# A four-layer graph network kernel: where the multiplied chunks of the last two layers lie, and when their one-hot tiles are made

**Profiler page.** How to read it: one execution, slowest core, us unless ns; L and a number is a source line. 1 busy time by engine, 2 the same in 40 slices (tenths; PEclk the granted TensorE clock), 3 DMA queues, 4 the chain that set the end, 5 groups by cost and what they waited for, 6 DMA issues and landing times. The chain is left out here.

```text
span 2110.3 us, 23002 instructions
## 1 busy us (share of the span) xinstructions
PE 1472.3 (70%) x6831; PEld 1142.4 (54%) x6831; DVE 1570.8 (74%) x2458; ACT 900.5 (43%) x1176; POOL 1348.8 (64%) x1404
## 2 busy tenths in 40 slices
PE   2777777877644666666662299999967428999990
PEld 1555655645543554555551177777745226877770
DVE  6877677767655898898995767777768367999882
ACT  1333333333226666776751144444437213434340
POOL 5777777777627777767773377777700417777754
PEclk9776676666666887787775599999975558999995
DMA  5422222222223554555552244444435313434331
GB/s 127 108 80 75 84 74 82 81 76 81 76 59 108 156 175 154 178 175 179 174 167 89 68 89 93 91 95 96 93 90 182 95 25 75 111 93 106 92 91 37
DMA packets 216424, 220.57 MB, mean 105 GB/s; under 512 B 107182, under 2 KB 170115, under 8 KB 216067
## 3 DMA queue, kind: packets, MB, share of 16 engines
q1 hardware_dynamic: 167555, 147.32, 23.6%
q0 software_dynamic: 45024, 58.36, 12.9%
q10 hardware_dynamic: 3744, 13.63, 1.7%
HBM read 117.72 MB, written 101.46 MB: 104 GB/s over the span
## 5 line engine op out<-in xcount | busy, mean ns | idle before, releaser
L605 POOL DMA_INDIRECT gathered<-table,idx x1272 | 1232.8, 969 | 528.7 <-issue 391.5
L1670 DVE COPY_PREDICATED spare<-spare,psum 64x512 f32<-64x512 uint8 x294 | 216.6, 737 | 145.8 <-ACT spare L1290 106.1
L941 PE MATMUL psum<-rounded 128*128 128x512 f32 x1092 | 266.2, 401 | 23.8 <-DVE rounded L1772 23.8
L941 PEld LDWEIGHTS psum<-rounded 128*128 128x128 f32 x1092 | 206.9, 193 | 66.7 <-issue 24.1
L638 POOL DMA_INDIRECT arena<-scan,rowidx x100 | 102.3, 1023 | 190.4 <-DMA scan<-ea 124.2
L1290 ACT ACTIVATE spare<-psum 64x512 f32<-64x512 f32 x82 | 48.3, 589 | 315.6 <-PE psum L941 315.0
L1092 ACT ACTIVATE arena<-psum 128x1024 f32<-128x1024 f32 x52 | 53.2, 1024 | 235.6 <-PE psum L728 143.7
L742 PE MATMUL psum<-ident,arena 128*128 128x128 f32 x416 | 99.5, 385 | 41.6 <-DVE arena L1522 20.8
L1772 DVE TENSOR_SCALAR_CACHE_REDUCE rounded<-spare,rowcol 128x1024 fp32r<-128x1024 uint16 x105 | 128.3, 1265 | 0.0
L941 PE MATMUL psum<-rounded_keep 128*128 128x512 f32 x480 | 127.4, 414 | 0.0
L1531 DVE TENSOR_TENSOR arena<-gathered,wgt 128x512 f32<-128x512 f32 x52 | 36.2, 696 | 116.6 <-DMA gathered<-table,idx 116.5
(11 more groups left out here) (270 smaller groups left out, 3449.7 us busy)
## 6 DMA issues: line engine op xcount, KB each, us to landing
scan<-arena SPq DMA_DIRECT2D x52, 768.0 KB, 4.0
scan<-ostage SPq DMA_DIRECT2D x130, 256.0 KB, 2.2
gathered<-table,idx POOLq DMA_INDIRECT x1272
d_mlp<-arena ACTq DMA_DIRECT2D x26, 512.0 KB, 2.7
arena<-d_mlp SPq DMA_DIRECT2D x52, 256.0 KB, 4.4
ea<-in_edge_attr SPq DMA_DIRECT2D x104, 128.0 KB
spare<-src_row SPq DMA_DIRECT2D x98, 128.0 KB, 3.4
spare<-src_quarter SPq DMA_DIRECT2D x98, 96.0 KB, 3.1
```

Source lines behind the costliest of these rows:

```text
L605: pool.indirect_dma_start(out=out[:, j, hf, :], out_offset=None, in_=tab[layer], in_offset=bass.IndirectOffsetOnAxis(ap=idx[:, j, hf * NCH ...
L941: last = nc.tensor.matmul(P[:, bank + t, :], parts[layer][n][:, b:b + 2, :].rearrange("p b d -> p (b d)"), tile(layer, m, u)[:, hf * CH:(h ...
L1670: picked = v.copy_predicated(rows[m % 2][halves[hf], :], quarter[m % 2][halves[hf], q - 1, :], P[halves[q % 2], bank + q // 2, :])
```

**Timings so far.**

| | before |
|---|---|
| median of 3 runs (lowest to highest) | 2112.9 us (2112.38 to 2113.97) |
| the profiled execution | 2112.08 us, span 2110.3 us |
| busy: PE, DVE, ACT, POOL | 1472.3, 1570.8, 900.5, 1348.8 us |
| share of the span: PE, DVE, ACT, POOL | 70%, 74%, 43%, 64% |
| gathers of chunks, `L605 POOL` | 1272, mean 969 ns |
| multiplied halves, `L941 PE`, `rounded` | 1092 products, mean 401 ns |
| one-hot tiles by `L1772 DVE` | 105, mean 1265 ns |

**Task.**

```python
h = relu(layernorm(x));  x = x + L0(h, edge_weight, src, dst)   # weighted neighbour mean, linear
h = relu(layernorm(x));  x = x + L1(src, dst, h, edge_attr_3)   # per-channel softmax over the edges
h = relu(layernorm(x));  x = x + L2(h, edge_attr_64, src, dst)
h = relu(layernorm(x));  x = x + L3(h, src, dst)

# L2
msg = mlp(concat([h[src], edge_attr_64]))    # linear, batch norm over all edges, silu
agg = segment_sum(msg, dst) / max(count, 1)
out = mlp(concat([h, agg]))                  # linear, batch norm over all nodes, silu
# L3
out = segment_sum(h[src], dst)
```

**Modification.** In the third layer 19 chunks are multiplied instead of 20, and in the last layer 22 instead of 21. Both lists now begin with chunk 0 and are spread anew. The first one-hot tiles of the third layer are made before the last rows of the second layer are awaited, and those of the last layer before the last rows of the third are awaited; the last layer's second set follows the table split. The loads that these need are issued earlier. In the last layer all three engines now run a multiplied chunk ahead: the first half of the next one comes before the fetched chunks in between and the second half after them. The scans of the third layer wait for the mask of the first four chunks, and only before the fifth for the rest.

```diff
@@ -54,7 +54,7 @@
...
-MULTIPLIED = {1: [7, 13, 19, 26, 32, 38, 45, 51], 2: [c for c in range(NCH) if c % 13 in (1, 3, 6, 8, 11)], 3: [c for c in range(NCH) if c % 5 in (1, 3)]}
+MULTIPLIED = {1: [7, 13, 19, 26, 32, 38, 45, 51], 2: [n * NCH // 19 for n in range(19)], 3: [c for c in range(NCH) if c % 12 in (0, 2, 5, 7, 9)]}
@@ -106,9 +106,9 @@
...
-
-            return {0: 0, 1: 0, 2: NQ, 3: NQ + len(FETCHED[2]) // 4}[layer] * 128 + n * 128
+        def n_gathered(layer, n, slot=0):
+
+            return {0: 0, 1: 0, 2: NQ, 3: NQ + len(FETCHED[2][slot::4])}[layer] * 128 + n * 128
@@ -518,8 +518,6 @@
...
             tail_row(1, 3 * D)
-            node_table(2, "w1a copied", tabs[:, :, 0:D])
-            sp.wait_ge(S("index parts stored"), 32)
@@ -529,11 +527,14 @@
...
+            sp.wait_ge(S("L1 distances made"), len(MULTIPLIED[1]) * NU)
+            sp.wait_ge(S("L1 quarters picked", 1), len(MULTIPLIED[1]))
             for m in range(2):
                 load_rows(2, m)
                 load_quarters(2, m)
             for c in range(2):
                 load_ea(c)
+            node_table(2, "w1a copied", tabs[:, :, 0:D])
             for c in range(NCH):
                 m = MULTIPLIED[2].index(c) if c in MULTIPLIED[2] else None
@@ -544,6 +545,10 @@
...
             load_keep()
+            sp.wait_ge(S("L2 quarters picked", 1), len(MULTIPLIED[2]))
+            for m in range(2):
+                load_rows(3, m)
@@ -553,9 +558,6 @@
...
-            for m in range(2):
-                load_rows(3, m)
-                load_quarters(3, m)
@@ -977,8 +979,6 @@
...
                 multiply(2, m, 0, 4)
-                if m == 0:
-                    l2_chunk(0)
                 l2_chunk(c)
@@ -1044,17 +1044,17 @@
...
             pe.wait_ge(*stage("h3 split"))
+            multiply(3, 0, 0, 0)
+            multiply(3, 0, 1, 2)
             for m, c in enumerate(MULTIPLIED[3]):
-                multiply(3, m, 0, 0)
-                if m == 0:
-                    l3_in(0)
-                for before in range(MULTIPLIED[3][m - 1] if m else 0, c):
-                    l3_out(before // 2, before % 2)
-                multiply(3, m, 1, 2)
+                if m + 1 < len(MULTIPLIED[3]):
+                    multiply(3, m + 1, 0, 0)
                 for other in after(3, m):
                     l3_in(other)
-            for c in range(MULTIPLIED[3][-1], NCH):
-                l3_out(c // 2, c % 2)
+                if m + 1 < len(MULTIPLIED[3]):
+                    multiply(3, m + 1, 1, 2)
+                for done in (c, *after(3, m)):
+                    l3_out(done // 2, done % 2)
@@ -1255,10 +1255,6 @@
...
             nc.scalar.activation(factors, factors, ACT.Exp).then_inc(stage_of("merge factors made"), 1)
-            for part in PARTS:
-                copy_channels(hT, "h2 transposed", "h2T copied", part)
-                copy_nodes(tabs[:, :, 0:D], 4, "w1a made", "w1a copied", part)
-
             def distances_and_onehots(layer, m):
@@ -1282,6 +1278,11 @@
...
+            distances_and_onehots(2, 0)
+            for part in PARTS:
+                copy_channels(hT, "h2 transposed", "h2T copied", part)
+                copy_nodes(tabs[:, :, 0:D], 4, "w1a made", "w1a copied", part)
+
             def first_quarter(layer, m, hf, bank):
                 if hf == 0:
@@ -1307,14 +1308,11 @@
...
-            distances_and_onehots(2, 0)
...
                 first_quarter(2, m, 0, 4)
-                if m == 0:
-                    l2_chunk(0)
                 l2_chunk(c)
@@ -1348,9 +1346,11 @@
...
             l2_body(NIT // 2 - 1, more=False)
+            distances_and_onehots(3, 0)
...
                 copy_channels(agg, "agg2 transposed", "agg2T copied", part)
+            act.wait_ge(S("L3 ACT onehots made"), len(ACT_U[3]))
             act.wait_ge(*stage("z made b"))
@@ -1362,19 +1362,20 @@
...
             act.wait_ge(*stage("z activated b"))
-            distances_and_onehots(3, 0)
-            for m, c in enumerate(MULTIPLIED[3]):
-                if m >= 2:
-                    before = MULTIPLIED[3][m - 2]
-                    act.wait_ge(S("scanned", before % 2), n_scanned(3, before // 2 + 1))
-                first_quarter(3, m, 0, 0)
-                for before in range(MULTIPLIED[3][m - 1] if m else 0, c):
-                    evacuate(3, before // 2, before % 2, 6 + before % 2)
-                if m + 1 < len(MULTIPLIED[3]):
-                    distances_and_onehots(3, m + 1)
-                first_quarter(3, m, 1, 2)
-            for c in range(MULTIPLIED[3][-1], NCH):
-                evacuate(3, c // 2, c % 2, 6 + c % 2)
+            act.wait_ge(*stage("z transposed b"))
+            distances_and_onehots(3, 1)
+            for m, c in enumerate([None] + MULTIPLIED[3]):
+                if m < len(MULTIPLIED[3]):
+                    if m >= 2:
+                        before = MULTIPLIED[3][m - 2]
+                        act.wait_ge(S("scanned", before % 2), n_scanned(3, before // 2 + 1))
+                    first_quarter(3, m, 0, 0)
+                    if 0 < m < len(MULTIPLIED[3]) - 1:
+                        distances_and_onehots(3, m + 1)
+                    first_quarter(3, m, 1, 2)
+                if m:
+                    for done in (c, *after(3, m - 1)):
+                        evacuate(3, done // 2, done % 2, 6 + done % 2)
@@ -1652,7 +1653,7 @@
...
-                upper = (arena[:, 4 * CH:4 * CH + NW] if layer == 1 else agg[:, 0:NW]).rearrange("p (b d) -> p b d", d=D)
+                upper = {1: arena[:, 4 * CH:4 * CH + NW], 2: agg[:, 0:NW], 3: arena[:, HALF - NW:HALF]}[layer].rearrange("p (b d) -> p b d", d=D)
@@ -1753,6 +1764,7 @@
...
+            make_onehots(2, 0, DVE_U[2])
@@ -1786,12 +1788,9 @@
...
             split_table(2, tabs[:, 0:NB, 0:D], "w1a split")
-            make_onehots(2, 0, DVE_U[2])
             for m, c in enumerate(MULTIPLIED[2]):
                 more = m + 1 < len(MULTIPLIED[2])
                 pick(2, m, 0, 4)
-                if m == 0:
-                    edge_stats(0)
                 if more:
@@ -1829,9 +1828,8 @@
...
             step(v.memset(scanb[1][:, CH - 1:CH], 0.0))
-            dve.wait_ge(S("first keep loaded"), 64)
-            dve.wait_ge(S("keep loaded"), 64)
-            with dve.Fori(0, NIT) as i:
+
+            def l2_scans(i):
                 for k in range(2):
@@ -1840,6 +1838,16 @@
...
+            dve.wait_ge(S("first keep loaded"), 64)
+            for i in range(NFIRST // 2):
+                l2_scans(i)
+            dve.wait_ge(S("keep loaded"), 64)
+            with dve.Fori(NFIRST // 2, NIT) as i:
+                l2_scans(i)
+
+            for k in range(2):
+                dve.wait_ge(S("scanned", k), n_scanned(2, NIT))
+            make_onehots(3, 0, DVE_U[3])
             merge_sum(2, invdeg[:, :], "L2 merged")
             dve.wait_ge(*stage("z copied"))
@@ -1873,19 +1881,24 @@
...
-            make_onehots(3, 0, DVE_U[3])
-            l3_scan(0)
+            make_onehots(3, 1, DVE_U[3])
+            pick(3, 0, 0, 0)
+            pick(3, 0, 1, 2)
+            l3_scan(MULTIPLIED[3][0])
             for m, c in enumerate(MULTIPLIED[3]):
-                more = m + 1 < len(MULTIPLIED[3])
-                pick(3, m, 0, 0)
+                following = m + 1 < len(MULTIPLIED[3])
+                more = m + 2 < len(MULTIPLIED[3])
+                if following:
+                    pick(3, m + 1, 0, 0)
                 if more:
-                    make_onehots(3, m + 1, DVE_U[3][:-1])
-                pick(3, m, 1, 2)
-                l3_scan(c)
-                if more:
-                    make_onehots(3, m + 1, DVE_U[3][-1:])
+                    make_onehots(3, m + 2, DVE_U[3][:2])
                 for other in after(3, m):
                     l3_scan(other)
+                if more:
+                    make_onehots(3, m + 2, DVE_U[3][2:])
+                if following:
+                    pick(3, m + 1, 1, 2)
+                    l3_scan(MULTIPLIED[3][m + 1])
```

More of the change, by code:

```diff
@@ L107, in n_chunks @@
             return past(n + before * NIT, each)
-        def n_gathered(layer, n):
-            return {0: 0, 1: 0, 2: NQ, 3: NQ + len(FETCHED[2]) // 4}[layer] * 128 + n * 128
+        def n_gathered(layer, n, slot=0):
+            return {0: 0, 1: 0, 2: NQ, 3: NQ + len(FETCHED[2][slot::4])}[layer] * 128 + n * 128
         def n_same(chunks, c):
@@ L546, in _ @@
             load_keep()
+            sp.wait_ge(S("L2 quarters picked", 1), len(MULTIPLIED[2]))
+            for m in range(2):
+                load_rows(3, m)
+                load_quarters(3, m)
             with sp.Fori(0, NIT // 2) as n:
@@ L1037, in l3_in @@
                 g = FETCHED[3].index(c)
-                pe.wait_ge(S("gathered", g % 4), n_gathered(3, g // 4 + 1))
+                pe.wait_ge(S("gathered", g % 4), n_gathered(3, g // 4 + 1, g % 4))
                 if g >= 2:
@@ L1674, in pick, with make_onehots @@
```

(8 more changed lines are left out.)

**Effect.** Change in run time: -1.4%.

The changed kernel takes 2081.9 us (median of 4 runs, 2080.18 to 2089.18), against 2112.64 us before (median of 4, 2112.25 to 2113.97): 30.7 us less. The ratio is 0.9863, with a 95% interval of 0.9845 to 0.9881. The profiled execution took 2089.18 us, with a span of 2087.4 us.

What follows compares the result with a forecast made beforehand. Three engines run close together: TensorE sets the third layer's end, GpSimd the last layer's pace. Gains of 11 + 4 - 3 + 5 + 8 = 25 us give 2088 us, between 2077 and 2102.

Steps and rivals of the forecast that it cites:

- Last layer, forecast 8 us: Last layer's loop: twelve chunks need about 71 us where they took 73, three engines equal; half given back, 8 us gained.
- VectorE's terms: Last layer, twelve chunks: 25 one-hot tiles, five picks of 4.4 and twelve scans of 1.28, put at 68 us of VectorE.
- the way to the other side: Both layers: in-order waits add 4 us per twelve chunks, some 35 us, giving 2120 us; slower by over 0.2%: chance 0.07.
- The fear that three full engines would hold each other up: Both layers: with all engines full, each in-order wait adds up, some 35 us; slower by over 0.2%: chance 0.07.
- One-hots made during the last rows, forecast 4 us: Third layer's start: first products start with the table split done, some 4 us earlier, as one-hots no longer follow it.
- new waits: Third layer: 3 us of new waits for gathers, set against the 4 us from the earlier first products.
- Third layer, forecast 11 us: Third layer's chunk loop: one multiplied chunk less saves about 11 us of TensorE, which sets the end.
- GpSimd end under TensorE: Third layer: 33 fetched chunks need 330 us of GpSimd from about 1205, still under TensorE's end near 1545.
- Mask waited for in parts, forecast 5 us: Third layer's scans: could start after the first activation near 1569.3 instead of 1574.84, 5 us.

**Why the prediction was right in sum and wrong in its shares.**

The time forecast was 2088 us, from 25 us of gain; 2081.9 us were measured, 30.7 us less than before. Direction and range held. Two of the terms were wrong and largely cancelled.

**The main cause.** The order of the work and the places of the multiplied chunks gave most of the gain, the counts less. With the new order and evenly spread lists but the old counts of 20 and 21, the kernel took 2089.43 us, ratio 0.9876 against 0.9863 for the whole change. Of the 27.4 us between the traces before and after, 11.9 of the last layer's 15.6 and 10.0 of the third layer's 11.5 came that way. The new counts in the old order took 2101.22 us, ratio 0.9935: 9.1 us less in the third layer, 1.9 more in the last. The two do not add up in the third layer, since together they meet a collision told below.

In the last layer two paths bound the loop. One is GpSimd's. It issues gathers without a pause, 313.3 us of them before; TensorE waited 1.43 us for the last one and had chunk 51, the last on the list and a multiplied one, still to multiply, so that 26.1 us lay between the last gather and the tail row. In the new order with 21 chunks and a list that ends at 49, the gathers took 317.3 us and only 10.3 followed. The other path is TensorE's. With 22 multiplied chunks it decides, and there the start counts: in the old order with a list from chunk 1 TensorE stood 8.81 us for the fourth fetched chunk and reached its fifth half 45.5 us after the first gather, and the loop took 341.4 us against 339.5 before. With chunks 0, 2 and 5 multiplied it has products until the gathers have come, the fifth half starts at 29.7, and the loop takes 323.9. Fetching 30 chunks instead of 31 made the loop 3.7 us shorter in the new order and 1.9 longer in the old. Whether the new order or the new end of the list shortened GpSimd's path was not taken apart: no run kept chunk 51 multiplied in the new order.

**Last layer, forecast 8 us, measured 15.6.** GpSimd did set the pace before, as forecast: from 1892 us on TensorE waited 1.3 to 1.5 us for gathers once in every five chunks. What was mis-sized is all that is not pace. The forecast took its 8 us from the steady stretches, 73 us for twelve chunks against 71; those came out as 73.4 and 71.4, but the new counts alone reached 71.6 and gained nothing. It named the start and gave it no term, and it did not look at what followed the last gather. The 8 itself is not half of what it names, for half of GpSimd's 10 us is 5; 2 us for every twelve of 52 chunks are 8.7. (Of its other sums, VectorE's terms add up to 69 us, not 68, and the way to the other side to 2123 us, not 2120.) The fear that three full engines would hold each other up did not come true: TensorE is busy 69.32 of 71.30 us.

**One-hots made during the last rows, forecast 4 us in the third layer.** The gap between the end of the split and the first product closed from 4.0 to 0.9 us, but the first twelve products then took 4.69 us instead of 4.06, and the first half ended 2.5 us earlier, not 4. At the old counts the layer's last products came 3.1 us earlier after the first gather, where 4 less 3 for new waits were forecast. In the last layer, making the one-hots late again cost 2.5 us in the loop.

**Third layer, forecast 11 us for one multiplied chunk less.** This is the term that failed in the changed kernel. In the new order, going from 20 to 19 shortened the stretch from first gather to first scan by 1.5 us, from 359.8 to 358.3; with the mask's load held back until the gathers had landed, it was 348.1, 11.7 less. So the price of 11 was right, and a collision took nearly all of it. One fetched chunk more makes the gathers end later, one multiplied chunk less frees the mask's space sooner, and the 3.4 MB load of the mask is issued just before the last gather (1541.37 and 1542.92; at the old counts the last gather was out 20.7 us before the load). That gather lands 12.14 us after its issue begins instead of 2.38, and TensorE stood 10.71 us for it. With the load held back the kernel took 2077.34 us, ratio 0.983 against 0.9863, and TensorE waited only 0.98 us for gathers in this layer, where 3 were allowed. The forecast had GpSimd end under TensorE and took that as safe; it had not asked what else would be on the DMA engines at that moment.

**Mask waited for in parts, forecast 5 us, measured nothing in the changed kernel.** With the whole mask waited for again the ratio was 0.9861 against 0.9863. In that run the mask had landed at 1552.8, and the first scan started at 1558.17, when its input was activated. The 5 us themselves came: from the last product to the first scan there are 7.2 us less than before (10.6 instead of 17.8). In the changed kernel the early load suffices for that, issued 13.7 us before TensorE summed the last fetched chunk (1541.4 and 1555.1), where before it was 0.7 us (1555.3 and 1555.9). At the old counts the load comes only 2.9 us before that sum and the stretch is still 10.9 us: the first scan starts at 1564.09 and the mask has landed at 1568.2, so there the parts did let the scans start earlier. With the load held back it is the same, the first four scans from 1553.2 and the mask at 1560.05. Neither kernel was run with a single wait, so what the parts are worth there is not shown.

In sum the two loops gave 27.1 us of the forecast 25, but as 11.5 and 15.6 where 17 and 8 stood. The medians differ by 30.7 us. The other 3 us or so are within what the unchanged stages vary by from one execution to another (the first gather of the third layer came between 1200.9 and 1209.5 us), so they are not put down to the change. That the sum came out near the forecast is luck in part: the last layer's 15.6 for 8 made up for the 10 us that the late gather took.

**What to carry to other kernels.**

When two engines produce the items of one in-order loop, write down each engine's path from end to end, with its start and with what follows its last item, before comparing the pace. Put items of the engine that can begin at once at the start, so densely that the other's first items have come when they are wanted, and let no long item lie behind the last one of the engine that makes no pause. A different split of the work pays only after that, and its worth can be nil without it. When a loop gets shorter, list what its end now meets: a bulk load that used to start after the last small transfer can start before it, and the small one then waits behind it.

**What the runs showed of the hardware.**

A gather of 128 rows of 256 bytes, issued 1.5 us after a load of 3.4 MB by another queue had begun to be issued, landed 12.14 us after the start of its issue; with nothing large in flight it took 2.38 us. The load itself landed 17 to 20 us after the start of its last issue. The Trainium skill, in "DMA: Bandwidth & Descriptors", section "Queues, rings and completion order", states that each DMA engine takes its queues in turn, but drains a whole packet of one before it turns to the next. That a small gather on a queue of its own is still held for most of the large load agrees with it if the mask's packets are long, and the trace records them so: 128 transfers of 24,576 bytes, each taking 1.92 us in the median, beside 2,048 bytes at a time for the gathers. The 9.8 us that the gather came later are the time of about five of them; this is an estimate from these two numbers.

The clock of TensorE was higher where its first products were not broken up. Windows at the start of the last layer's loop, before and changed (the last three numbers are granted clock, DMA share and GB/s):

```profile
1730.00:1754.00 24.00, 18.08 (x65) 14.30 (x65) 16.06 (x25) 5.37 (x7) 18.25 (x19) 0.72 0.22 47
```

```profile
1722.00:1745.00 23.00, 20.49 (x83) 16.85 (x84) 14.16 (x21) 1.51 (x3) 17.57 (x18) 0.84 0.24 45
```

The mean granted clock was 0.72 and 0.84 (1 is the level of 2.4 GHz), over windows in which TensorE stood idle for 5.9 and 2.5 us. Before the change the first three halves took 7.73, 8.65 and 6.18 us with pauses between them, and now 20.13 in one piece. The Trainium skill, in "TensorE: Matmul & The Clock Gate", Part 1, says that activity is what releases the engine from its throttled clock; the trace agrees, as the slow halves are those after a long wait and after pauses. Over the whole loop the mean does not tell starts apart: it was 0.99 in the changed kernel, and 0.97 both in the old order with the new counts and in the new order with the old counts, whose start is unbroken but which waits 9.02 us near its end. The same 1472 products and transposes took 310.8 us of busy time in the old order with the new counts and 307.4 in the changed kernel.
